# A third buffer for the normalised tile, arguments in pairs, and four buffers for the low images

### Which function is being tuned?

```python
x = x + L0(_gn(x))   # _gn: groups of 32 channels, no affine
x = x + L1(_gn(x))
# L0: 4x4 mean pool -> qkv (1x1) -> 8-head cosine attention on 256 positions
#     -> bilinear resize to 64x64 -> 1x1 projection to 1024 channels -> batch norm over all images
# L1, for every group of 32 channels (512 groups):
hw = w1 @ cat(row means, column means) + b1
gated = gx * sigmoid(xh) * sigmoid(xw)
x1 = channelwise norm(gated) * gamma + beta
x2 = w_pw @ (depthwise 3x3(gx) + b_dw) + b_pw
fm = abs(rfft2(gx, ortho)).mean(-1), resized to 64x64
wts = softmax(mean(x1)) . x2 + softmax(mean(x2)) . x1
out = gx * sigmoid(wts + fm * sum(w_fp) + b_fp)
```

### Which lines change?

The normalised tile `X` gets three buffers in place of two, so a new quarter waits for the multiplication of three tiles ago and not of two. VectorE's multiplications of tile i-1 are put elsewhere in the period: one before the new quarters 0 and 3, one before quarters 1 and 2, two after the squares. The row sums are copied one step earlier, and three small operations of the softmax weight are moved ahead of the wait for the row gate. TensorE's four `arguments` become two calls; each issues four matmuls on four groups of 32 rows, into four banks, where before a call issued two on two groups. The first is issued after the row sums, the second waits for the second sigmoid. ScalarE copies the last row spectrum before the third square pass. The hardware loops hold six periods in place of two. SyncE stores a map before it waits to load the next tile.

In the stage before, the low images get four buffers in place of two, ScalarE makes the mid part in place of VectorE, and the sixteen small matmuls of column sums (with their copies and stores) are issued between the low images and not ahead of them. The sums over the attention output are split in six, and four of them are taken into the image stage; the projection weights are loaded earlier; the batch statistics are reordered, with fewer passes over the variance (not shown below).

```diff
     return {"c_" + n: np.ascontiguousarray(a, dtype=np.float32) for n, a in c.items()}
 
 
-ARG_ROWS = [0, 3, 1, 2]
+ARG_ROWS = [0, 1, 3, 2]
...
         XS = carve(PIX)
-        X = [carve(PIX) for _ in range(2)]
+        X = [carve(PIX) for _ in range(3)]
...
-            sp.wait_ge(vector_image_end.sem, vector_image_end.at(B - 1, "cov"))
-            sp.wait_ge(tensor_image_end.sem, tensor_image_end.at(B - 1, "cov"))
-            sp.wait_ge(tensor_head.sem, tensor_head.at(B * PAIRS - 1, "out"))
-            sp.wait_ge(scalar_head.sem, scalar_head.at(B * PAIRS - 1, "exp"))
+            sp.wait_ge(scalar_squares.sem, scalar_squares.at(B * TPB - 1, "sq"))
+            sp.wait_ge(pool_fold.sem, pool_fold.at(B * TPB - 1, "fours"))
...
-            with sp.Fori(0, B) as b:
+            for b in range(B):
                 for k in range(2):
...
                         elif s == 1:
-                            sp.wait_ge(vector_low.sem, vector_low.at(n, "mid"))
+                            sp.wait_ge(scalar_mid.sem, scalar_mid.at(n, "mid"))
                         else:
                             sp.wait_ge(pool_low.sem, pool_low.at(n, "lo"))
-                        dst = low3[s, :, bass.ds(b * TPB, TPB)]
-                        src = part[k][s].rearrange("p (t c) -> p t c", t=TPB)
-                        sp.dma_start(dst[16 + k * P:16 + (k + 1) * P], src).then_inc(lows[k], 16)
+                        dst = low3[s, :, b * TPB:(b + 1) * TPB]
+                        src = part[n % 4][s].rearrange("p (t c) -> p t c", t=TPB)
+                        sp.dma_start(dst[16 + k * P:16 + (k + 1) * P], src).then_inc(lows[n % 4], 16)
...
+            for j in range(4):
+                sp.wait_ge(lows[j], 16 * (6 * B // 2))
...
+                map_out(i, 0)
+                if load:
                     load_x(i + 2)
-                map_out(i, 0)
...
-                    pool.wait_ge(vector_low.sem, vector_low.at(n, "mid"))
-                    pool.tensor_tensor(part[k][2], ylow[k], part[k][1], op=ALU.subtract).then_inc(pool_low.done("lo"), 1)
-
-            low(0)
...
+            def low_hi(n):
+                act.wait_ge(vector_add.sem, vector_add.at(n, "c1"))
+                if begun(n - 4):
+                    act.wait_ge(lows[n % 4], 16 * (6 * (n // 4)))
+                act.activation(part[n % 4][0], ylow[n % 4], ACT.Copy).then_inc(scalar_low.done("hi"), 1)
+
+            def low_mid(n):
+                act.wait_ge(vector_low.sem, vector_low.at(n, "rest"))
+                act.activation(part[n % 4][1], ylow[n % 4], ACT.Copy).then_inc(scalar_mid.done("mid"), 1)
+
...
 
-            def low(b):
-                for k in range(2):
-                    act.wait_ge(vector_add.sem, vector_add.at(2 * b + k, "c1"))
...
+            for n in range(2 * B):
+                low_hi(n)
+                if begun(n - 1):
+                    low_mid(n - 1)
+                if n % 2 == 1 and begun(n - 3):
+                    low_columns(n // 2 - 1)
+            low_columns(2 * TPB - 1)
+            low_mid(2 * B - 1)
...
-                for k in range(4):
-                    rows_done(i, k)
-                    if k == 0:
-                        gate_softmax(i)
-                    if new:
-                        front(i + 1, 1 - u, k)
+                rows_done(i, 0)
+                gate_softmax(i)
+                if new:
+                    front(i + 1, 1 - u, 0)
+                rows_done(i, 1)
+                if new:
+                    front(i + 1, 1 - u, 1)
+                rows_done(i, 2)
+                rows_done(i, 3)
+                if new:
+                    front(i + 1, 1 - u, 2)
+                    front(i + 1, 1 - u, 3)
...
                                   op=ALU.add).then_inc(vector_image_end.done("cov"), 1)
 
+            def osum_part(k):
+                o, (b0, b1) = k % 2, ((0, 7), (7, 14), (14, 16))[k // 2]
+                dve.tensor_reduce(osum[:, o, b0 * PW:b1 * PW].rearrange("p (b w) -> p b w", w=PW),
...
-            for o in range(2):
-                dve.tensor_reduce(osum[:, o, :].rearrange("p (b w) -> p b w", b=B), oall[:, o, :, :].rearrange("p b (h w) -> p b w h", h=PH),
-                                  axis=AX.X, op=ALU.add).then_inc(vector_bn.done(f"osum{o}"), 1)
-            dve.wait_ge(vector_bn.sem, vector_bn.at(0, "osum1"))
+            osum_part(4)
...
+            def low_add(n):
                 dve.wait_ge(tensor_low.sem, tensor_low.at(n, "y"))
-                if begun(n - 2):
-                    dve.wait_ge(pool_low.sem, pool_low.at(n - 2, "lo"))
+                if begun(n - 4):
+                    dve.wait_ge(pool_low.sem, pool_low.at(n - 4, "lo"))
                 for c in range(2):
                     s = slice(c * 512, c * 512 + 512)
-                    dve.tensor_tensor(ylow[k][:, s], bank[2 * k + c][:, :], bbet[:, s], op=ALU.add).then_inc(vector_add.done(f"c{c}"), 1)
-
-            def low_split(n, k):
+                    dve.tensor_tensor(ylow[n % 4][:, s], bank[2 * (n % 2) + c][:, :], bbet[:, s], op=ALU.add).then_inc(vector_add.done(f"c{c}"), 1)
+
+            def low_rest(n):
                 dve.wait_ge(scalar_low.sem, scalar_low.at(n, "hi"))
-                dve.tensor_tensor(ylow[k], ylow[k], part[k][0], op=ALU.subtract).then_inc(vector_low.done("rest"), 1)
-                dve.wait_ge(vector_low.sem, vector_low.at(n, "rest"))
-                dve.tensor_copy(part[k][1], ylow[k]).then_inc(vector_low.done("mid"), 1)
-
...
+            for b in range(B):
+                if b + 1 < B:
                     if begun(b - 1):
...
+                    dve.tensor_copy(ob[1 - b % 2], oall[:, :, b + 1, :]).then_inc(vector_ob.done("ob"), 1)
+                if b == 0:
+                    column_rows()
+                for n in (2 * b, 2 * b + 1):
+                    low_add(n)
+                    if begun(n - 1):
+                        low_rest(n - 1)
+            low_rest(2 * B - 1)
...
-            def normalise_quarters(i, u, quarters):
+            def normalise_quarters(i, u, x, quarters):
...
-                    if begun(i - 2):
-                        dve.wait_ge(vector_back.sem, vector_back.at(i - 2, f"mul{ARG_ROWS.index(q)}"))
-                    dve.tensor_scalar(natural_rows(X[u], q), XS[:, q * 1024:q * 1024 + 1024].rearrange("p (h w) -> p h w", w=64),
+                    if begun(i - 3):
+                        dve.wait_ge(vector_back.sem, vector_back.at(i - 3, f"mul{ARG_ROWS.index(q)}"))
+                    dve.tensor_scalar(natural_rows(X[x], q), XS[:, q * 1024:q * 1024 + 1024].rearrange("p (h w) -> p h w", w=64),
...
+            def softmax_weight(i):
+                dve.wait_ge(scalar_gate.sem, scalar_gate.at(i, "expcol"))
+                dve.reciprocal(SM[:, 13:14], SM[:, 11:12]).then_inc(vector_gate.done("rsum"), 1)
+                dve.wait_ge(vector_gate.sem, vector_gate.at(i, "rsum"))
+                dve.tensor_tensor(SM[:, 14:15], SM[:, 12:13], SM[:, 13:14], op=ALU.mult).then_inc(vector_gate.done("s2"), 1)
+                dve.wait_ge(vector_gate.sem, vector_gate.at(i, "s2"))
+                dve.tensor_tensor(SM[:, 15:16], colw[:, GAMMA:GAMMA + 1], SM[:, 14:15], op=ALU.mult).then_inc(vector_gate.done("sg"), 1)
+
...
-                dve.wait_ge(scalar_gate.sem, scalar_gate.at(i, "expcol"))
-                dve.reciprocal(SM[:, 13:14], SM[:, 11:12]).then_inc(vector_gate.done("rsum"), 1)
-                dve.wait_ge(vector_gate.sem, vector_gate.at(i, "rsum"))
                 dve.wait_ge(pool_gate.sem, pool_gate.at(i, "rstd"))
-                dve.tensor_tensor(SM[:, 14:15], SM[:, 12:13], SM[:, 13:14], op=ALU.mult).then_inc(vector_gate.done("s2"), 1)
-                dve.tensor_tensor(SM[:, 15:16], colw[:, GAMMA:GAMMA + 1], SM[:, 6:7], op=ALU.mult).then_inc(vector_gate.done("sg"), 1)
-                dve.wait_ge(vector_gate.sem, vector_gate.at(i, "sg"))
-                dve.tensor_tensor(SM[:, 16:17], SM[:, 14:15], SM[:, 15:16], op=ALU.mult).then_inc(vector_gate.done("alpha"), 1)
+                dve.tensor_tensor(SM[:, 16:17], SM[:, 15:16], SM[:, 6:7], op=ALU.mult).then_inc(vector_gate.done("alpha"), 1)
...
-            def multiply(i, u, q):
-                if q == 0:
-                    if begun(i - 1):
-                        dve.wait_ge(vector_out.sem, vector_out.at(i - 1, "mean3"))
-                    dve.tensor_copy(MEAN, PAR[u][:, 2:10:7]).then_inc(vector_back.done("mean"), 1)
+            def keep_mean(i, u):
+                if begun(i - 1):
+                    dve.wait_ge(vector_out.sem, vector_out.at(i - 1, "mean3"))
+                dve.tensor_copy(MEAN, PAR[u][:, 2:10:7]).then_inc(vector_back.done("mean"), 1)
+
...
                 dve.tensor_scalar(SIG[r], SIG[r], 0.5, MEAN[:, 0:1], ALU.mult,
                                   ALU.add).then_inc(vector_out.done(f"mean{q}"), 1)
 
-            def period(i, u, new=True):
+            def period(i, u, x, new=True):
 
                 back = begun(i - 1)
```

(135 more changed lines are left out.)

200 lines of the change are left out of this document (102 added, 98 removed).

### What does the profiler show before the change?

How to read it: one execution, slowest core, us unless ns; L and a number is a source line. 1 busy time by engine, 2 the same in 40 slices (tenths; PEclk the granted TensorE clock), 3 DMA queues, 4 the chain that set the end, 5 groups by cost and what they waited for, 6 DMA issues and landing times.

```text
span 6581.2 us, 141466 instructions
## 1 busy us (share of the span) xinstructions
PE 5850.6 (89%) x46582; PEld 4742.3 (72%) x46582; DVE 5393.3 (82%) x10321; ACT 5073.5 (77%) x7335; POOL 1270.8 (19%) x554
## 2 busy tenths in 40 slices
PE   1888887679999999999999999999999999999998
PEld 1666664267777777777777777777777777777776
DVE  3677774668888888888888888888888888888887
ACT  4788861168888888888888888888888888888887
POOL 7999970300000000000000000000000000000000
PEclk8888887989999999999999999999999999999998
DMA  7888851423333333333333333333333333333332
GB/s 286 297 300 298 298 209 42 163 93 124 125 122 120 121 120 121 125 126 122 122 120 120 120 120 120 120 120 122 125 126 121 120 121 120 120 123 125 125 122 101
DMA packets 529058, 945.37 MB, mean 144 GB/s; under 512 B 380944, under 2 KB 414832, under 8 KB 496240
## 3 DMA queue, kind: packets, MB, share of 16 engines
q1 hardware_dynamic: 495616, 936.28, 40.5%
q10 hardware_dynamic: 33280, 8.39, 0.5%
q0 software_dynamic: 112, 0.05, 0.0%
HBM read 622.70 MB, written 321.91 MB: 144 GB/s over the span
## 4 chain that ended last, share of the span: by engine, by line
issue 81%; POOL 13%; PE 2%; DVE 1%; DMA 1%; ACT 1%; POOLq 0%; SPq 0%; DVEq 0%; ACTq 0%
POOL arena L517 8%; POOL arena L553 2%; POOL arena L557 2%; POOL arena L521 1%; POOL arena L534 1%; DMA arena<-in_x 1%; PE pair L1504 0%; PE pair L1691 0%; PE pair L1494 0%; PE pair L1555 0%; PE pair L1665 0%; PE pair L1586 0%; PE pair L1682 0%; PE pair L1865 0%; ACT arena L587 0%
## 5 line engine op out<-in xcount | busy, mean ns | idle before, releaser
L1748 PE MATMUL pair<-turn,arena 128*128 128x164 f32 x8192 | 1230.7, 306 | 99.4 <-DVE arena L1235 63.7
L1748 PEld LDWEIGHTS pair<-turn,arena 128*128 128x128 f32 x8192 | 1149.8, 190 | 231.5 <-issue 172.6
L1789 PE MATMUL pair<-dft_row,arena 128*128 128x128 f32 x8192 | 1036.4, 280 | 0.9 <-ACT arena L752 0.6
L553 POOL TENSOR_TENSOR arena<-arena 128x1 f32<-128x1 f32 x128 | 123.3, 963 | 4442.5 <-DVE arena L1212 4442.5
L1789 PEld LDWEIGHTS pair<-dft_row,arena 128*128 128x128 f32 x8192 | 956.1, 192 | 23.2 <-ACT arena L772 17.1
L1819 PE MATMUL pair<-arena,dft_col 64*128 64x256 f32 (+1 forms) x8192 | 946.2, 381 | 0.0
L1195 DVE SCALAR_TENSOR_TENSOR arena<-arena,pair 128x1024 f32<-128x1024 f32 x512 | 622.2, 1215 | 271.2 <-PE pair L1721 259.6
L1819 PEld LDWEIGHTS pair<-arena,dft_col 64*128 64x128 f32 x8192 | 778.1, 189 | 80.8
L772 ACT ACTIVATE arena<-pair 128x1024 f32<-128x1024 f32 x512 | 519.8, 1015 | 221.2 <-PE pair L1789 221.2
L1299 DVE TENSOR_TENSOR arena<-arena 128x1024 f32<-128x1024 f32 x512 | 673.8, 1316 | 17.0 <-DVE arena L1293 0.2
L1385 DVE SCALAR_TENSOR_TENSOR arena<-arena 128x1024 f32<-128x1024 f32 x512 | 645.6, 1281 | 29.8 <-ACT arena L825 11.7
(11 more groups left out here) (234 smaller groups left out, 9997.0 us busy)
## 6 DMA issues: line engine op xcount, KB each, us to landing
arena<-in_x SPq DMA_DIRECT2D x256, 2048.0 KB, 7.7
out<-arena SPq DMA_DIRECT2D x512, 512.0 KB, 4.0
arena<-low SPq DMA_DIRECT2D x768, 68.0 KB, 2.6
low<-arena SPq DMA_DIRECT2D x96, 256.0 KB, 2.0
map_turn<-arena SPq DMA_DIRECT2D x256, 64.0 KB, 2.3
arena<-map_turn SPq DMA_DIRECT2D x1024, 16.0 KB
col_sums<-arena ACTq DMA_DIRECT2D x32, 256.0 KB, 4.0
arena<-col_sums SPq DMA_DIRECT2D x128, 64.0 KB, 3.8
```

The costliest lines, as they stand in the source:

```text
L1748: ins = mm(at_, X[u][:, (c0 + c) * P:(c0 + c + 1) * P], turn[:, :], start=True, stop=True)
L1789: ins = mm(bank[2 + 2 * (k % 2) + c // 4][:, (c % 4) * P:(c % 4 + 1) * P], data, dft_row[:, :], start=True, stop=True)
```

### How fast was the old version?

| | before |
|---|---|
| median of 3 | 6587.49 us (6582.51 to 6587.97) |
| profiled execution, its own time | 6582.97 us |
| its span | 6581.2 us |
| PE / DVE / ACT / POOL busy, share of the span | 89% / 82% / 77% / 19% |
| 1065 to 1135 us: PE / DVE busy | 37.2 / 42.0 us |
| 1135 to 1330 us: PE / DVE / ACT / POOL busy | 126.9 / 106.3 / 40.4 / 66.6 us, clock 0.95, DMA share 0.49 |
| 2400 to 6500 us (4100 us of tiles): PE / DVE / ACT busy | 3855.6 / 3598.5 / 3369.2 us, clock 1.00 |

### What was predicted before the run?

TensorE (38.2 us busy) and VectorE (35.6 us) were both taken to hold the 40.6 us tile's pace. 6587 - 130 (tiles) - 95 (stages before) = 6362 us; predicted 6360 us, between 6260 and 6460.

### Faster or slower?

Slower: a run takes 2.3% more time than it did.

The changed kernel takes 6734.96 us (median; 6731.97 to 6740.78), the kernel before 6587.03 us in the same comparison: a ratio of 1.0227, 95% interval 1.0209 to 1.0245. It is 148 us slower, where 227 us less were forecast.

The account below looks back on a forecast made before the run.

Parts of the forecast that it names:

- Low images and statistics, 95 us less: Stages before the tiles: four buffers about 45 us less, column sums and shorter statistics the rest, together 95 us.
- 43 + 22 = 65 us: Before the low images: column sums (43 us) move out; attention-output sums, earlier weights and shorter statistics give about 22 us.
- 45 - 15 = 30 us: Low images: four buffers make TensorE's 117.5 us the bound, about 45 us less; column sums there cost about 15 us.
- The tile 1.0 us less, 130 us in all: Stage of tiles: each tile 1.0 us less than 40.6 us, times 128 is 130 us.
- The waits of about 0.5 us each for the new quarters and the column gate: Tiles, TensorE: earlier new quarters remove its waits of about 0.5 us each for them and the column gate.
- Two arguments 1.99 us, on four row groups about 1.0 us: Tiles, TensorE: two arguments go from 1.99 us to about 1.0 us, 2.0 us less per tile.
- most is not paid out: Tiles: most of TensorE's 2.0 us is lost to the last row spectrum's wait and sigmoids leaving ScalarE no room.
- VectorE fills 0.93 us of waiting with small operations: Tiles, VectorE: three small operations fill its 0.93 us row-gate wait; the gate itself comes about 0.5 us sooner.
- The way to slower that was named: Tiles: TensorE waits for last spectrum, second sigmoid, late sums, net 1.2 us more per tile, 6646 us; chance of slower 0.05.

### Why was the prediction wrong?

The step that failed is the stage of tiles. It was forecast 1.0 us shorter per tile and became 1.82 us longer, because the forecast put at nothing the clock behind TensorE's idle time and the price of a longer loop body.

**The main cause.** In every tile TensorE now waits about 1.96 us for VectorE's frequency sums (0.4 us before), and behind that wait, in 20 of 30 tiles looked at, its granted clock is at the lower of its two levels: the first row transform of the next tile takes 3.4 to 3.8 us in place of 2.03 us, and VectorE waits for it. With seven matmuls that compute nothing put into this wait, the changed kernel took 6553.86 us in place of 6734.96 us, so the low clock behind the wait costs about 181 us, more than the whole loss of 148 us. The Trainium skill, "TensorE: Matmul & The Clock Gate", section "What's actually happening", says that a gate passes all or half of the clock pulses by how busy TensorE has been. This case's trace agrees: the clock was 0.59 over the slow transform, 0.94 over the tiles, and 1.00 before the change.

**The cause of the wait is the new order of VectorE's work.** Two multiplications (2.56 us) now stand between the last quarter and the sums. The quarters come sooner, so TensorE ends its transposes sooner and then stands idle until the sums. VectorE's own chain did not get shorter: 24.9 us from the row gate to the sums, against 24.3 us before. With the old order put back, and buffers, pairs and loop kept, TensorE waited 0.58 us, the first transform took 2.03 us, and the kernel took 6509.42 us, 226 us less than the changed kernel. Not all of that is the clock: at full clock too a tile is about 0.5 us shorter with the old order.

**The loop of six periods is the second cause, and a part of the change.** Three buffers and two alternating ones come back to the same place after six periods, so the loop body grew from two periods to six. Every jump back leaves TensorE idle for 2.9 us with no releaser in the trace (15 times in 4100 us), and a slow transform follows. Six periods in the kernel before cost 173 us there. In the changed kernel, whose clock was already low in most tiles, writing out TensorE's loop gave 62 us; the two costs do not add. One of the queues that carry instructions moved 29 packets (0.48 MB) before and 394 (6.46 MB) after; it is TensorE's, since it moved 350 with TensorE's loop written out and 394 as before with VectorE's written out. The 350 came without such a stall, so the stall belongs to the jump to a long body and not to the amount fetched. That the code is being fetched during the stall fits these numbers, but no run shows it. The Trainium skill, "Advanced Engine Details and Errata", section "ISA Cache", gives TensorE 128 KB in lines of 16 KB or 256 instructions. By that page, an estimate: about 660 passes and weight loads per tile (two times 32494 in the 4000 us, or 98.5 tiles, of the kernel before) are some 41 KB, so two periods fit and six do not. The packets of 6.46 MB / 394 = 16.4 KB agree with the line, and the 29 packets before with a body of two periods that is kept.

**VectorE's loop matters through the same wait.** Written out, its chain is 24.3 us in place of 24.9 us, TensorE waits 1.5 us and not 1.96 us, fewer tiles are slow, and the kernel took 6570.72 us, 164 us less. VectorE's own stall of 1.5 us at each jump goes as well; how much of the 164 us is its share was not separated. In the kernel before, writing out both loops shortened the chain as much (24.3 to 23.7 us) but gave 24 us only. What in the looped form lengthens the chain was not isolated.

**The causes do not add up, each works through the others.** Filling the wait gave 181 us, the old order 226 us, writing out both loops 242 us, and any one of them alone more than pays the loss of 148 us. With both loops written out in either kernel, the changed one took 6492.65 us and the one before 6558.63 us: then the change is 66 us faster, all of it from the stages ahead of the tiles. With loops of six periods in both the changed one is 23 us faster (6734.96 against 6757.84 us, with intervals that just overlap). So compared in the same form of loop the change does not slow the kernel; against the kernel before as it stood, it also brings the longer loop. At a jump of that loop a tile takes some 5 us more, of which the stall itself is 3.0 us and the slow transform behind it 1.7 us.

Point by point:

- *Low images and statistics, 95 us less.* Nearly right: 84.1 us, though its two parts missed in opposite directions. The low images' matmuls start 44.4 us sooner (1143.8 to 1099.4 us), where the column sums taken out and the shorter statistics were to give 43 + 22 = 65 us; they last 37.2 us less (161.4 to 124.2 us), where 45 - 15 = 30 us were forecast. With four buffers ScalarE's hi copy no longer waits for stores (130 us before), TensorE sets the pace with 115.1 us, and the column sums wait 0.5 us in place of 33.7 us.
- *The tile 1.0 us less, 130 us in all.* This is the step that failed: the tile got 1.82 us longer. The forecast summed durations at full clock and never asked what a longer idle stretch does to TensorE's clock, nor what six periods in a loop cost. A sign of the first stood in the trace of before: from 1065 to 1135 us TensorE was busy 37.2 of 70 us, and its clock was 0.75. The waits of about 0.5 us each for the new quarters and the column gate went, as forecast, but others grew, from 2.4 us per tile in all to 4.3 us.
- *At full clock the size was nearly right for the old order only.* Quiet tiles take 39.65 us with the old order in the changed kernel (before 40.6 us), about 40.1 us in the new order with the wait filled. So the new order loses about 0.5 us per tile even at full clock.
- *Two arguments 1.99 us, on four row groups about 1.0 us.* Right: eight passes take 1.14 us, and the group is 22.8 us in place of 42.4 us for ten tiles. That most is not paid out was right as well: with the pairs undone the kernel took 6710.89 us, 24 us less than the changed one. What the pairs save goes into waits for ScalarE's row spectrum (0.75 us) and sigmoid (0.65 us).
- *VectorE fills 0.93 us of waiting with small operations.* The wait went, and 0.92 us of waiting for ScalarE's square of the gated tile came: a gain turned into a new wait.
- *The way to slower that was named.* It had the right wait, the late sums, but priced only the idle time (1.2 us per tile, 6646 us). The clock behind it and the jump were missing, and with them 89 us.

What stays open: with both loops written out and the old order the kernel took 6439.61 us, 65 us above what its quiet tiles promised, as six tiles of fifteen still took about 41 us, one of them after a wait for the sums of only 0.6 us. Why a slow stretch comes in one tile and not in the next, after equal waits, no run here shows. With both loops written out in the new order there is a pattern: the waits are all 1.44 to 1.47 us, but slow transforms come in groups of about four tiles, each shorter than the one before (3.66, 3.51, 3.38 and 3.24 us), then the transform takes 2.03 us for some five tiles, and so on. So the length of the wait does not decide alone.

### What carries over to other kernels?

When the engine with the most work is made faster or fed sooner, find out where its new idle time collects: several short gaps cost little, one long gap in front of work on the path can halve TensorE's clock for that work. Here filling the gap with matmuls that nobody needs gave 181 us, and the order that keeps the gap short gave 226 us. Before a rotation of three buffers is taken, count what it does to the loop body: watch the instruction queues' packets in the profile and waits without a releaser at the first work after the jump. And compare two kernels in the same form of loop as well: here the sign of the change turned with it.

### What did the runs show of the hardware that was not expected?

- A wait of 1.8 to 2.2 us per tile, on an engine about 90% busy (3682.7 of 4100 us), was followed in two tiles of three by a stretch at the lower clock: sixteen passes took 3.4 to 3.8 us in place of 2.03 us. With waits of about 1.5 us tiles of one run took 39.5 us or 41.1 us after the same wait. With waits of 0.4 us in the kernel before none was slow.
- A jump back to a body of six periods stalls TensorE for about 3 us each time (48.6 us in 16 jumps) and VectorE for 1.5 us (22.8 us in 15), but the same code written out runs without a stall.
- In these sequences TensorE's 32-row matmuls overlap on four groups of rows: eight passes of 512 columns in 1.14 us, where eight on two groups took 1.99 us.
